# ScalarE scales the mixed normalisation, and that of the last token block moves behind the first staging of the layers

## What was changed

The product of the mixed normalisation goes from VectorE, which keeps the reciprocal, to ScalarE. In the first block of programs this is done for token blocks 0 to 2 only. For the last one GpSimd writes the sum into a buffer that both blocks of programs see (`xm_last`); in `layers`, ScalarE squares it, takes the root, loads the table and scales it, all behind the staging of block 0. TensorE transposes it behind the projections of block 0, and ScalarE copies the transpose behind its copy of the values of block 0. The staging of block 3 waits for that copy.

```diff
@@ class Kept
+        self.xm_last = sb("xm_last", [P, P])
+        self.last_var, self.last_std, self.last_rstd = (sb(f"last_{x}", [P, 1]) for x in ("var", "std", "rstd"))
@@ linear_attention, tensor
-            for f in range(FULL):
+            for f in range(FULL - 1):
                 pe.wait_ge(norm_m.done, f + 1)
@@ linear_attention, scalar
+            def scale_mixed(f):
+                act.wait_ge(norm_m.inverted, f + 1)
+                act.activation(xm[:, f, :], xm[:, f, :], ACT.Copy, scale=norm_m.rstd[:, f:f + 1])\
+                   .then_inc(norm_m.done, 1)
...
-            for f in range(FULL + 1):
-                if f < FULL:
-                    square_out(f)
-                    norm_o.root(act, f)
+            for f in range(FULL):
+                square_out(f)
+                norm_o.root(act, f)
                 if f >= 1:
                     square_mixed(f - 1)
                     norm_m.root(act, f - 1)
+                    scale_mixed(f - 1)
                 if f >= 2:
                     copy_x(f - 2)
-
-            act.preload_act_table_set("natural_log_exp_and_others")
-            copy_x(FULL - 1)
+            copy_x(FULL - 2)
@@ linear_attention, vector
-            def scale_mixed(f):
-                norm_m.scale(dve, f, xm[:, f:f + 1, :], xm[:, f:f + 1, :])
+            def invert_mixed(f):
+                dve.wait_ge(norm_m.rooted, f + 1)
+                dve.reciprocal(norm_m.rstd[:, f:f + 1], norm_m.std[:, f:f + 1]).then_inc(norm_m.inverted, 1)
...
-            for f in range(FULL + 2):
+            for f in range(FULL + 1):
...
                 if f >= 2:
-                    scale_mixed(f - 2)
+                    invert_mixed(f - 2)
@@ linear_attention, gpsimd
-                pool.tensor_tensor(xm[:, f, :], xc[:, f, :], o[:, f, :], ALU.add).then_inc(mixed, 1)
+                pool.tensor_tensor(xm[:, f, :] if f < FULL - 1 else kept.xm_last[:, :], xc[:, f, :], o[:, f, :],
+                                   ALU.add).then_inc(mixed, 1)
@@ layers, tensor
@@ project
+                if n == 0 and (use, c) == ("v", 1):
+                    turn_last()
@@ out_project
+                if n == 0:
+                    pe.wait_ge(S["last_kept"], 1)
...
+            def turn_last():
+                pe.wait_ge(S["last_scaled"], 1)
+                pe.transpose(p_wo, kept.xm_last[:, :], ident).then_inc(S["last_turned"], 1)
@@ layers, scalar
+            def square_last():
+                act.activation(xcsq[:, :], kept.xm_last[:, :], ACT.Square, accum_out=kept.last_var[:, :])\
+                   .then_inc(S["last_squared"], 1)
+                act.wait_ge(S["last_squared"], 1)
+                act.activation(kept.last_std[:, :], kept.last_var[:, :], ACT.Sqrt, scale=1.0 / P, bias=eps[:, 0:1])\
+                   .then_inc(S["last_rooted"], 1)
+                act.preload_act_table_set("natural_log_exp_and_others")
+
+            def scale_last():
+                act.wait_ge(S["last_inverted"], 1)
+                act.activation(kept.xm_last[:, :], kept.xm_last[:, :], ACT.Copy, scale=kept.last_rstd[:, :])\
+                   .then_inc(S["last_scaled"], 1)
+
+            def keep_last():
+                act.wait_ge(S["last_turned"], 1)
+                act.activation(x0T[:, 1 + (FULL - 1) * P:1 + FULL * P], p_wo, ACT.Copy).then_inc(S["last_kept"], 1)
@@ stage
+                if n == FULL - 1:
+                    act.wait_ge(S["last_kept"], 1)
...
+                if n == 0:
+                    square_last()
+                    scale_last()
@@ copy_v
+                if n == 0 and c == 1:
+                    keep_last()
@@ layers, vector
+            dve.wait_ge(S["last_rooted"], 1)
+            dve.reciprocal(kept.last_rstd[:, :], kept.last_std[:, :]).then_inc(S["last_inverted"], 1)
```

More of the change, by code:

```diff
@@ L663, in layers @@
             "maxed max_taken summed inverted weighted residual1 hatted gated x_ready "
+            "last_squared last_rooted last_inverted last_scaled last_turned last_kept "
             "q_folded k_folded q_added q_scaled k_added k_scaled"
```

## What the kernel has to compute

```python
x = L0_attn_X
x = x + _layernorm(_L0_attn_ref(_layernorm(x), Wq, Wv, q_norm_w, v_norm_w))   # first stage
x = x + _layernorm(_L0_ffn_ref(_layernorm(x), Wqkv, ...))                     # second stage

# _L0_ffn_ref, 6 times:
x = attn_layer(shift_tokens(x), Wqkv[i], q_scale[i], k_scale[i], Wo[i]) + x
x = ffn_layer(shift_tokens(x), ln_g[i], ln_b[i], W1[i], b1[i], W2[i], b2[i]) + x
```

## The kernel as it stood

| what | value |
| --- | --- |
| time before, median of 3 executions | 443.77 us (443.69 to 444.07) |
| the profiled execution | 443.17 us, span of its slowest core 441.4 us |
| spans of the eight cores | 437.6 to 441.4 us |
| busy share of the span: TensorE, VectorE, ScalarE, GpSimd | 88%, 73%, 69%, 65% |
| mean granted TensorE clock of the slowest core | 0.969 |
| granted clock from 42.0 to 52.0 us, and from 52.0 to 62.0 us | 0.50, and 1.00 |
| first projection of the layers starts | 46.16 us |

### One profiled run, no edit

The page is one execution under the profiler, slowest core; times in us unless marked ns, Lnnn a source line. Parts: engine busy times, 40 slices in busy tenths (PEclk is TensorE's granted clock), DMA queues, the critical chain, the costliest instruction groups (busy, mean ns, idle before and its releaser), DMA issues.

```text
span 441.4 us, 11448 instructions; the slowest of 8 cores (437.6 to 441.4 us)
## 1 busy us (share of the span) xinstructions
PE 387.2 (88%) x4118; PEld 274.7 (62%) x4118; DVE 321.2 (73%) x786; ACT 306.0 (69%) x686; POOL 287.9 (65%) x278
## 2 busy tenths in 40 slices
PE   1782759999999999999999999999999999998765
PEld 0441226677677767667767767776776776776544
DVE  4766478878687787869678787867878786876532
ACT  4516436578777777878777787877778787776744
POOL 9564397986576868666676866658686765767000
PEclk9987689999999999999999999999999999999996
DMA  5890040440625323552417344071542404042200
GB/s 96 269 307 30 0 97 8 91 91 9 163 85 138 94 52 73 166 122 74 97 29 211 65 120 107 3 190 65 130 104 43 91 10 95 9 90 56 42 1 18
DMA packets 94061, 39.06 MB, mean 89 GB/s; under 512 B 82104, under 2 KB 92086, under 8 KB 93238
## 3 DMA queue, kind: packets, MB, share of 16 engines
q1 hardware_dynamic: 93574, 37.82, 34.5%
q10 hardware_dynamic: 432, 0.52, 0.9%
HBM read 18.21 MB, written 0.20 MB: 42 GB/s over the span
## 4 chain that ended last, share of the span: by engine, by line
PE 75%; ACT 6%; issue 4%; DVE 2%; POOL 2%; ACTq 0%; POOLq 0%; DVEq 0%
PE tile L795 22%; PE tile L805 11%; PE tile L849 9%; PE tile L864 8%; PE pm_a L884 8%; PE pm_a L913 6%; PE pm_b L925 3%; ACT pT L1041 3%; PE pm_b L913 2%; PE tile L843 2%; PE pm_a L890 2%; PE pm_b L901 2%; ACT xs L1057 1%; DVE mid L1285 1%; POOL rot L1389 1%
## 5 line engine op out<-in xcount | busy, mean ns | idle before, releaser
L1400 POOL TENSOR_TENSOR squares<-squares 128x512 f32<-128x512 f32 x76 | 76.1, 1001 | 67.0 <-ACT squares L1009 64.0
L795 PE MATMUL tile<-wqkv,xs 128*128 128x512 f32 x228 | 116.8, 613 | 2.8 <-ACT xs L992 1.7
L1407 POOL TENSOR_TENSOR rot<-rot,root 128x512 f32<-128x512 f32 x76 | 76.9, 1043 | 37.7 <-DVE root L1223 37.7
L1389 POOL TENSOR_TENSOR rot<-rot,rot_sin 128x512 f32<-128x512 f32 x76 | 94.4, 1274 | 0.0
L1177 DVE TENSOR_TENSOR rot<-tile,table 128x512 f32<-128x512 f32 x76 | 52.2, 687 | 40.8 <-ACT squares L1009 38.4
L1189 DVE TENSOR_TENSOR rot_sin<-tile,table 128x256 f32<-128x256 f32 x152 | 56.6, 414 | 0.0
L795 PEld LDWEIGHTS tile<-wqkv,xs 128*128 128x128 f32 x228 | 37.6, 197 | 17.6 <-issue 13.3
L805 PE MATMUL tile<-square,rot 128*128 128x128 f32 x304 | 44.1, 279 | 4.6 <-POOL rot L1407 4.6
L1009 ACT ACTIVATE squares<-tile 128x512 f32<-128x512 f32 x76 | 43.2, 594 | 7.1 <-PE tile L795 6.6
L805 PE MATMUL tile<-square,probs 128*128 128x128 f32 x304 | 44.1, 278 | 4.1 <-ACT probs L1028 0.7
L805 PEld LDWEIGHTS tile<-square,probs 128*128 128x128 f32 x304 | 33.4, 141 | 22.7 <-issue 15.8
(11 more groups left out here) (133 smaller groups left out, 678.1 us busy)
## 6 DMA issues: line engine op xcount, KB each, us to landing
vwin<-vtok SPq DMA_DIRECT2D x114, 128.0 KB, 3.0
wqkv<-in_wqkv SPq DMA_DIRECT2D x6, 1536.0 KB, 7.8
vwin<-vtok SPq DMA_DIRECT2D x76, 64.0 KB, 2.3
wo<-in_wo SPq DMA_DIRECT2D x6, 512.0 KB, 5.0
w<-in_w SPq DMA_DIRECT2D x6, 341.0 KB, 3.1
scales<-in_scales SPq DMA_DIRECT2D x1, 768.0 KB
w<-in_w SPq DMA_DIRECT2D x12, 64.0 KB
x<-in_x SPq DMA_DIRECT2D x4, 128.0 KB, 5.3
```

The source lines that it names most:

```text
L795: pe.matmul(dst[:, c * 512:(c + 1) * 512], xs1[:, n % 2, :], wqkv[:, layer % 2, k * INNER + c * 512:k * INNER + (c + 1) * 512], start=True ...
L1389: pool.tensor_tensor(r, r, rot_sin[:, k, heads_of(half), :, :].rearrange("p h a d -> p (h a d)"), ALU.add)\
L1400: pool.tensor_tensor(kept_part, kept_part, added_part, ALU.add).then_inc(S[f"{use}_folded"], 1)
L1407: pool.tensor_tensor(r, r, bcast(root[:, n % 2, heads], 2, DH), ALU.mult)\
```

## On the chip

Run time stayed within half a per cent, down by 0.31%.

| what | before | after |
| --- | --- | --- |
| median of 11 executions each | 443.53 us (443.07 to 444.07) | 442.40 us (440.09 to 443.16) |
| ratio after / before | | 0.9969, 95% interval 0.9957 to 0.9980: 1.4 us less |
| profiled execution, span of its slowest core | 443.17, 441.4 us | 441.68, 439.9 us |
| spans of the eight cores | 437.6 to 441.4 us | 436.5 to 439.9 us |
| mean clock of the slowest core | 0.969 | 0.965 |

The kernel is faster by 1.4 us (0.31%). The instructions are as many as before (11448), and the engines are as busy.

A forecast was written before the change was run, and what follows sets the result against it. A serial chain on ScalarE, not TensorE, was taken to bound the kernel between the blocks of programs. Saving 1.7 us there and about 0.35 us of VectorE's pace brings the first staging 2.1 us earlier: 441.6 us, range 440.5 to 443.0.

The forecast's parts named there:

- The bound: Between the two blocks of programs: a serial ScalarE chain, not TensorE, sets the pace until the first staging at 45.48 us.
- The switch: From the third token block's root to the first staging: reciprocal, product, transpose, copy and block switch end at 43.75, saving 1.7 us.
- The pace: First block of programs: VectorE loses its 0.41 us product, worth about 0.35 us once, at the last block's weighing.
- The moved work: Behind the first staging: about 2.4 us of ScalarE work ends 0.3 us after the first k projection is due, absorbed.
- The clock behind the first projections: Early layers: 2.1 us stay if the clock rises as long after the start; sooner gives up to 1 us more, or later.
- strongest way to miss: Layers: full clock no earlier, second half-clock stretch 3 us longer, eating 1.5 us or more; 443.6 us; chance of same 0.11.
- The rest of the layers: Later steps of the layers: a rhythm set by TensorE, simply starting earlier.

## Looking back

### Why the range held, and why less than the forecast gain arrived

The main cause of the outcome is the move. The last block's square, root, table load, product and transpose no longer stand between GpSimd's last sum and the first staging, a stretch that fell from 3.32 to 1.72 us. With the last block moved and the product of the other three left on VectorE that stretch was the same 1.72 us, and the kernel took 441.76 us against 442.91. With the product of all four blocks on ScalarE and the last block left in place it was 4.05 us, and the time did not change (442.5 against 442.91 us, ratio 0.9997). ScalarE's product adds 0.6 us to the 1.6 of the move, so the first staging comes 2.2 us earlier. The time fell by only 1.4 us. TensorE's clock gave part of the rest back in the layers; how much of it is not exactly known.

- **The bound.** The forecast took a serial chain on ScalarE, with a table load of 1.28 us, as what holds up the layers. That was right: with the chain out of the way the layers started as much earlier as it had become shorter.
- **The switch.** It put the saving at 1.7 us, by reciprocal, product, transpose, copy and the 0.28 us of the switch itself. Measured: 1.60 us; the product took 0.40 us, where the sum had a copy's 0.28. The Trainium skill, ScalarE: Activation LUTs, section "What ACT_TABLE_LOAD costs", gives about 1283 ns for the load and about 1380 ns more for a drain. This trace agrees on the first, 1.28 us. It does not show the second: the load started at 43.29 us, 0.02 us after the root ended, and the product at 44.59 us, 0.02 us after the load ended.
- **The pace.** VectorE without its product was to give 0.35 us once. Measured: from the third weighing to the fourth 3.74 us instead of 4.19 in every core, 0.45 us, and 0.18 us more after it. VectorE added the fourth output 0.44 us sooner after the last weighing, but ScalarE, now with the product and the copy, took it up 0.29 us after its end instead of 0.03 (at 38.04 us, when the sum had been there since 37.75). The term was under-sized by 0.28 us. With the saving at the switch this makes 2.2 us, against 2.1 forecast.
- **The moved work.** It was to be absorbed, and was. ScalarE's first square in the layers came 2.33 us after the first projection instead of 2.11, and in cores with the clock's rise at the same distance the first transpose of k followed 15.2 us after that projection in both kernels. The extra transpose at 50.32 us fell into a pause, where TensorE next waited for ScalarE's copy of v.
- **The clock behind the first projections.** The forecast let the 2.1 us stand if the clock rose as long after the first projection as before, and thought that an earlier rise could only give more. This is the step that failed. The rise came 5.1 to 5.9 us after the first projection in seven of eight cores before, and 3.8 to 4.5 us in five of eight after. Those five did reach the first transpose of k sooner (15.2 to 15.3 us instead of 15.6 to 16.0), but in the pause that follows the clock fell and came back after 6.8 us instead of 3.4, which made the way from that transpose to the first score 6.6 to 7.0 us instead of 5.4 to 5.6. An early rise and the long half clock went together in every profiled core whose pause was not filled: 6.8 us in the 19 with a rise within 4.5 us of the first projection, 3.4 us in the other 29. This cost 0.63 us of the mean, less the 0.24 us won ahead of it. The forecast's strongest way to miss had such a longer second stretch, but tied it to a full clock that comes no earlier than before; it came earlier, at 46.1 to 48.7 us instead of 48.0 to 52.0. With the pause filled by nine unused matmuls the way took 4.40 us in every core of either kernel, and the two kernels were 2.7 us apart.
- **The rest of the layers.** It was to keep its rhythm and simply start earlier. It did in six cores. In two the clock fell to 0.50 for 3.4 us at about 408 us (in core 1 after 3.4 us in which TensorE was busy for 2.07); they took 375.0 us from the first score to the end, the others 372.8 to 373.6. Since the time is that of the slowest core, few such cores are enough. With two unused matmuls in the pauses there, the changed kernel took 440.85 us and the kernel before 443.21: the difference became 2.3 us, about what the staging had gained.

So the measured 442.4 us lies inside the range of 440.5 to 443.0, and the gain of 1.4 us is two thirds of the 2.1 forecast. Part of the missing 0.8 us of 2.2 is TensorE's clock in the layers: with either place filled the two kernels were farther apart, 2.7 and 2.3 us, though the intervals of these gaps overlap that of the plain pair (0.8 to 1.9 us). That it is all of the missing time is not shown. In the mean of the eight cores of the two profiles the layers gave back only 0.20 us. The start of the kernel, ahead of the first weighing, came 0.36 us later, and the stretch from the first to the third weighing took 0.27 us more, mostly because the clock of one core more than before stood at 0.50 there until 26 us or later; the change touches neither. The time is that of the slowest core, and there the layers weigh more: the slowest core after had both the long half clock behind the pause (6.95 us from transpose to score) and the fall near the end (375.04 us to the end), the slowest before had neither (5.61 and 373.58 us). The share of each of the two places in the time of the slowest core is not exact: only one execution of each kernel was profiled, and the places where the clock steps differ from core to core. The Trainium skill, TensorE: Matmul & The Clock Gate, section "Part 1: The HAM clock gate", says that one kernel shows different numbers of slow matmuls from run to run, since the gate's own timing is not tied to the kernel's start. The eight cores of one profile agree: in the changed kernel the rise came between 3.8 and 6.2 us after the same instruction.

### What to carry to other kernels

A function-table load and a tail that only later work needs don't belong between two blocks of programs; put them behind the first instruction that the next block's busiest engine waits for. Moving a product to the engine that also holds the table load is worth nothing unless the load leaves that path too. A saving ahead of a long TensorE stretch can change how long the clock stays low in its pauses, so look at the clock of all cores: a gain in the mean can be lost again in the slowest, and a few unused matmuls in a pause can hold it. Before comparing two profiles, look for stretches that the change doesn't touch and that differ all the same, here by 1.1 us or more from core to core.

### What the runs showed of the hardware

- With a pause of 4.2 to 4.8 us of TensorE the clock fell to 0.50 and stayed there for either 3.4 or 6.8 us. Nine unused 128x256 matmuls (4.05 us) in the pause kept it at 1.00. The changed kernel with them was 4.1 us faster than the kernel before (ratio 0.9907, four executions), without them 1.4 us (0.9969).
- The clock fell not only in long pauses: near the end of the changed kernel's core 1 it fell after 3.4 us in which TensorE was busy for 2.07 us and no single pause was over 0.7 us. With two unused matmuls in those pauses it stayed at 1.00 in all eight cores.
- In the first block of programs, in all 64 cores profiled, those whose clock was back at 1.00 by 25.2 us needed 8.2 to 8.9 us from VectorE's first weighing to its third, and those at 0.50 until 26.0 us or later 10.0 to 10.3 us. Every kernel had cores of both kinds.
- A product with a scale for each partition took ScalarE 0.40 us from SBUF and its 128x128 copies from PSUM 0.26 to 0.28 us; VectorE took 0.41 us for the same product of blocks 0 to 2, while GpSimd was at work, and 0.29 us for the last block's, at 43.60 us, with GpSimd idle.
- The eight cores spread from 436.5 to 439.9 us on the same work. Over all executions the fastest and the slowest core are 4.5 us apart on the mean in the changed kernel, 2.9 us in the kernel before (on the two chips of the experiments).
